# Transposes of x and of the output sum in halves, one half behind a step

## The chip, the cores and the metric

One NeuronCore of a Trainium2 chip runs the whole program. The metric is the time of one execution on the device in microseconds; 734.0 us is the median of three runs of the kernel before (733.72 to 735.02). TensorE multiplies, VectorE and ScalarE work elementwise, SyncE issues the DMAs, GpSimd prepares constants. Each engine has a queue of its own, worked off in order; they meet by semaphores.

## The reference, cut to what matters

```python
# x (2, 1024, 256), cond (2, 256), both f32
ae    = layernorm(cond, ln_g, ln_b)
xw    = gelu(ae @ w1 + b1) @ w2 + b2           # 256 x 8 and 256 x 8 per batch row
layer = base + einsum('bdr,bkr->bdk', x_a, x_b)
x     = x + x + einsum('btc,bco->bto', x, layer)     # called y below: 2x + x @ layer
h     = cond
for t in range(1024):                          # a chain: every step needs the one before
    h = tanh(h @ Wh + y[:, t] @ Wx + b)
    out[:, t] = y[:, t] + h
```

The weights Wh are large (a factor 5.885), so the products of a step keep two f16 parts of the weights and of h.

## The kernel before, in words

Channels lie on the 128 partitions: 256 channels are two halves of 128 (index m), two batch rows (b) are columns. A step's state has 128 x 4 values. Time goes in 32 blocks of 32 steps; a block has half A (16 steps, u = 0 to 15) and half B.

TensorE's `chain_step` is the core of a step. From h of step u it adds, into the sums for the next steps: eight products with h_pre, a first f16 version of h (lines 300 and 369); four with h_rnd, the f16 rounding, into `pre` (their first two let ScalarE start the next h_pre); four with h_lo, the f16 remainder, into `acc`. ScalarE then makes h_pre (line 573), p_f (579), h_rnd (581) and h_f (583) by tanh; VectorE makes h_lo = p_f - h_pre (743). `load_weights` (296) puts the first weight tile of each group into the array ahead of its wait.

What isn't on the chain is written by hand behind certain steps, in `half_steps` of each engine:

- `turn_out` (u=1, not in the very first half): TensorE transposes o_sum (128 partitions x 64, f32), the sum of y and h over the half before, to 64 rows x 128 in PSUM tile p_w; VectorE copies it to o_row at u=3 (`row_out`, 731), and SyncE stores that.
- `input_products` (u=2 to 4): six products a step that seed `pre` of the other half with y @ Wx + b; VectorE copies these seeds to `acc` in two steps (`seed`, 738).
- `turn_x` (half A, u=5): TensorE transposes 32 steps of x (128 x 128, f32) into p_w; VectorE takes it to x_f (`keep_x`, u=6, 694) and to two f16 parts (697, 701); SyncE refills x_in.
- `layer_products` (half A, five steps from LAYERS+1): 32 products of x and the layer into p_w. VectorE makes y from them (`finish_y`, 707) and its two f16 parts (712, 716).
- Clears of semaphores: two at u=6 (`clear_states`) and one at u=7, on TensorE's queue, ahead of what these steps add. `take` waits for a semaphore and clears it.

The constants set the steps: FILL 2 (6 in the first half), LAYERS 8, SEED 10.

Of the kernel before, what the change touches and what calls it, by code (L numbers as in the profile page):

```python
# [34 lines left out]
P = 128  # L35
# [5 lines left out]
COLS = NM * NB  # L41
BLOCK = 32
HALF = BLOCK // 2
# [3 lines left out]
A, B = 0, 1  # L47


def cond_recurrence(nc, x, cond, base, w1, b1, w2, b2, ln_g, ln_b, wx, wh, b, out):  # L50
    ctx = ExitStack()
    with ctx:
        def sb(name, shape, dt=F32):
            return ctx.enter_context(nc.sbuf_tensor(name, shape, dt))

        def pb(name, shape, dt=F32):
            return ctx.enter_context(nc.psum_tensor(name, shape, dt))

        def sem(name):
            return ctx.enter_context(nc.semaphore(name))  # L60


        ident = sb("ident", [P, P])
# [36 lines left out]
        x_in = sb("x_in", [P, P])  # L100
# [9 lines left out]
        o_sum = sb("o_sum", [P, HALF * COLS])  # L110
        o_row = sb("o_row", [HALF * COLS, P])
# [3 lines left out]
        acc = [pb(f"acc{par}", [P, 512]) for par in range(2)]  # L115
        pre = [pb(f"pre{half}", [P, NM, 512]) for half in range(2)]
        p_w = pb("p_w", [P, 512])
        p_f = pb("p_f", [P, 512])


# [48 lines left out]
        s_xload = sem("s_xload")  # L169
        s_xfree = sem("s_xfree")  # L170
        s_xturn = sem("s_xturn")
        s_xsplit = sem("s_xsplit")
        s_ymm = sem("s_ymm")
        s_ysplit = sem("s_ysplit")
        s_osum = sem("s_osum")
        s_oturn = sem("s_oturn")
        s_orow = sem("s_orow")
# [18 lines left out]
        def take(eng, s, n):  # L196

            eng.wait_ge(s, n)
            eng.sem_clear(s)
# [14 lines left out]

        MOST = (HALF - 1) * COLS

        FILL, FIRST_FILL, LAYERS, SEED = 2, 6, 8, 10

        def z_cols(half, u):
            at = (half * (HALF // 2) + u // 2) * COLS  # L220
# [68 lines left out]

        @block.tensor  # L290
        def _(pe):
            turned = [0]

            def load_weights(w):

# [9 lines left out]
            def turn_x():  # L305

                turned[0] += 1
                pe.wait_ge(s_xload, 16 * turned[0])
                nc.tensor.transpose(p_w[:, 0:P], x_in[:, :], ident[:, :]).then_inc(s_xturn, 1)  # L309

            def turn_out():

                take(pe, s_osum, 1)
                nc.tensor.transpose(p_w[0:HALF * COLS, 0:P], o_sum[:, :], ident[:, :]).then_inc(s_oturn, 1)  # L314

            def turn_last():

# [28 lines left out]
            def share(todo, n, k):  # L346

                return todo[k * n:(k + 1) * n]
# [8 lines left out]
            def clear_states(half):  # L357

                pe.sem_clear(s_hpre[half])
                pe.sem_clear(s_hrnd[half])  # L360
# [36 lines left out]
            def half_steps(half, first=False, last=False):  # L397


                for u in range(1 if first else 0, HALF):  # L400
                    if SEED <= u < SEED + 2 and not (last and half == B):
                        take(pe, s_seed[u % 2], 1)
                    if first and u < 3:
                        pe.wait_ge(s_seed[u % 2], 1)
                    chain_step(half, u, last=last and half == B and u == HALF - 1)
                    if first and 3 <= u < 5:
                        pe.sem_clear(s_seed[u % 2])
                    if u == 1 and not first:
                        turn_out()
                    fill = u - (FIRST_FILL if first else FILL)  # L410
                    if 0 <= fill < 3 and not (last and half == B):
                        if fill == 0 and half == B:
                            take(pe, s_ysplit, 1)
                        if first and fill == 0:
                            pe.wait_ge(s_layer, 2 * NB)
                            pe.wait_ge(s_yrest, 1)
                        filled = input_products(1 - half, share(INPUT, 6, fill))
                        if fill == 2:
                            filled.then_inc(s_fill, 1)
                    if u == 6 and not first:  # L420
                        clear_states(1 - half)
                    if u == 7 and not first:
                        pe.sem_clear(s_hlo[1 - half])
                    if half == A and not last:
                        if u == 5:
                            turn_x()
                        if u == LAYERS + 1:
                            take(pe, s_xsplit, 1)
                        if LAYERS < u <= LAYERS + 5:
                            begin, end = LAYER_SHARE[u - LAYERS - 1:u - LAYERS + 1]  # L430
                            product = layer_products(LAYER[begin:end])
                        if u == LAYERS + 5:
                            product.then_inc(s_ymm, 1)
# [19 lines left out]
            for k in range(NM):  # L453
                last = nc.tensor.transpose(acc[0][:, k * NB:(k + 1) * NB], cond_n[:, k * P:(k + 1) * P],
                                           ident[0:NB, 0:NB])
# [10 lines left out]
            for mo in range(NM):  # L466
                for k in range(NM):
                    last = nc.tensor.matmul(p_w[:, 256 + mo * NB:256 + (mo + 1) * NB], w1_f[:, k, mo * P:(mo + 1) * P],
                                            ae[:, k, :], start=k == 0, stop=k == NM - 1)
# [5 lines left out]
            for n, (q, k) in enumerate(W2_PIECES):  # L475
                if n == 2:
                    turn_x()
                for pw, ready in ((0, s_w2hi), (1, s_w2lo)):
                    pe.wait_ge(ready, n + 1 if n < len(W2_PIECES) - 1 else len(W2_PARTS))
                    for r in range(RANK):  # L480
                        c = 64 + (q * RANK + r) * 2 * NB
                        w = w2_s[:, pw, k, columns(q)].rearrange("p (d r) -> p r d", r=RANK)
                        last = nc.tensor.matmul(acc[0][:, c:c + 2 * NB], w[:, r, :],
                                                hid_s[:, k].rearrange("p s b -> p (s b)"),
                                                start=False, stop=True, skip_group_check=True)
# [24 lines left out]
            for bb in range(NB):  # L510
                rows = slice(bb * 4 * RANK, (bb + 1) * 4 * RANK)
# [41 lines left out]
            for bb in range(NB):  # L553
                rows = slice(bb * 4 * RANK, (bb + 1) * 4 * RANK)
# [131 lines left out]
        def _(dve):  # L686
            px = p_w[:, 0:P].rearrange("p (t m b) -> p m b t", m=NM, b=NB)

            turned = [1]
# [6 lines left out]
            def split_x_high():  # L696
                nc.vector.tensor_copy(x_s[:, 0], px).then_inc(s_own, 1)
# [30 lines left out]
            def row_out():  # L728
                take(dve, s_oturn, 1)
                take(dve, s_ofree, 1)  # L730
                nc.vector.tensor_copy(o_row[:, :], p_w[0:HALF * COLS, 0:P]).then_inc(s_orow, 1)

            def seed(half, par):

# [16 lines left out]
            def half_steps(half, first=False, last=False):  # L751
                for u in range(1 if first else 0, HALF):
                    chain_step(half, u)
                    if first and u == 1:
                        y_high0(B)
                        dve.wait_ge(s_yhi0, 2)
                        y_low0(B, s_yrest)
                    if first and 2 <= u < 2 + 2 * NB:
                        layer_low((u - 2) // NM, (u - 2) % NM)
                    if not first:  # L760
                        if u == 0:
                            dve.wait_ge(s_hkeep[half], 1)
                            sum_out(1 - half)
                        if u == 1:
                            dve.sem_clear(s_hf[1 - half])
                            dve.sem_clear(s_hkeep[1 - half])
                        if u == 2 and half == A:
                            keep_y()
                        if u == 3:
                            row_out()  # L770
                    if SEED - 1 <= u < SEED + 1 and not (last and half == B):

                        if u == SEED - 1:
                            take(dve, s_fill, 1)
                        dve.wait_ge(s_hkeep[half], u + 1)
                        seed(1 - half, (u - 1) % 2)
                    if half == B and not last and u == 0:
                        split_y_low()
                    if half == B or last:
                        continue  # L780
                    if u == 6:
                        keep_x()
                    if u == 7:
                        split_x_high()
                    if u == LAYERS:
                        split_x_low()
                    if u == LAYERS + 6:
                        finish_y()
                    if u == LAYERS + 7:
                        split_y_high()  # L790

            def y_to(dst, half):
# [4 lines left out]
            def y_high0(half):  # L797
                t = slice(half * HALF, (half + 1) * HALF)
                nc.vector.tensor_copy(cols(y_s[:, 0, t]), cols(y_new[:, t])).then_inc(s_yhi0, 1)
# [34 lines left out]
            for k in range(NM):  # L834
                last = nc.vector.tensor_scalar(ae[:, k, :], acc[0][:, k * NB:(k + 1) * NB], vec_c[:, 0, k:k + 1],
                                               vec_c[:, 1, k:k + 1], ALU.mult, ALU.add)
# [35 lines left out]
            for bb in range(NB):  # L872
                last = nc.vector.tensor_reduce(ab_f[:, :, bb, :], pab[:, :, bb].rearrange("p s (q r) -> p q r s", r=RANK),
                                               mybir.AxisListType.X, ALU.add)
# [64 lines left out]
```

## Time and profile before

| | |
|---|---|
| median of the runs | 734.0 us |
| profiled execution | 736.2 us, its span 734.4 us |
| TensorE busy, products and weight loads | 669.0 us (91%) and 632.0 us (86%) |
| ScalarE, VectorE busy | 500.0 us (68%), 282.5 us (38%) |
| DMA | 13 GB/s of HBM traffic over the span |
| the chain that ended last | PE 76%, ACT 15%, issue 5%, DMA 2% |

PE is TensorE's products, PEld its weight loads, DVE VectorE, ACT ScalarE. The chain that ended last follows the work back from the last instruction, at each step to what released it. The first 26 us are the prologue: loads, and the layer weights from cond. After it the slices of the span are all alike. A product is given with a modelled duration, most of it the way through the array, so products lie over each other in the rows: three products of "0.22" start about 0.027 apart and take 0.165 each.

### The profile page before, as it was taken

How to read it: one execution, taken by the hardware profiler on the slowest of the kernel's cores; microseconds unless marked ns; L12 is line 12 of the kernel's file. 1: busy time of each engine (PE TensorE's matmuls, PEld its weight loads, DVE VectorE, ACT ScalarE, POOL GpSimd, SP SyncE). 2: the span in 40 equal slices, each digit the busy share in tenths (PEclk: the TensorE clock that was granted, in tenths of full speed). 3: DMA queues.
4: the chain of work that ended last, by engine and by line, in shares of the span. 5: the costliest groups of instructions: out<-in, count | busy, mean ns of one | idle time of the engine just before them, and what ended most of it. 6: DMA issues, size and time to landing. Idle time of an engine off the chain costs nothing.

```text
span 734.4 us, 45930 instructions
## 1 busy us (share of the span) xinstructions
PE 669.0 (91%) x18809; PEld 632.0 (86%) x18809; DVE 282.5 (38%) x1548; ACT 500.0 (68%) x5151; POOL 6.2 (1%) x18
## 2 busy tenths in 40 slices
PE   6999999999999999999999999999999999999997
PEld 5888888888888888888888888888888888888886
DVE  6633333333333333333333333333333333333332
ACT  6666666666666666666666666666666666666665
POOL 3000000000000000000000000000000000000000
DMA  8000000000000000000000000000000000000000
GB/s 291 11 7 9 12 11 10 11 10 7 11 12 9 11 10 6 12 11 9 12 9 7 12 11 10 11 8 8 11 12 9 11 11 5 12 11 9 8 8 5
DMA packets 12261, 12.35 MB, mean 17 GB/s; under 512 B 1802, under 2 KB 11029, under 8 KB 12057
## 3 DMA queue, kind: packets, MB, share of 16 engines
q1 hardware_dynamic: 11979, 9.46, 4.3%
q8 instruction: 148, 2.42, 1.4%
q14 instruction: 56, 0.46, 0.2%
q0 software_dynamic: 64, 0.00, 0.0%
q10 hardware_dynamic: 14, 0.00, 0.0%
HBM read 7.36 MB, written 2.10 MB: 13 GB/s over the span
## 4 chain that ended last, share of the span: by engine, by line
PE 76%; ACT 15%; issue 5%; DMA 2%; SPq 1%; DVE 0%
PE acc L369 31%; PE acc L300 18%; ACT h_pre L573 15%; PE pre L369 8%; PE pre L300 6%; PE p_w L326 4%; PE pre L342 4%; PE p_w L314 3%; DMA wx_f<-wx_dram 2%; PE p_w L309 1%; PE pre L339 1%; SPq L230 1%; ACT lay_s L587 0%; PE pre L492 0%; SPq L240 0%
## 5 line engine op out<-in xcount | busy, mean ns | idle before, releaser
L573 ACT ACTIVATE h_pre<-pre 128x2 f16<-128x2 f32 x2046 | 240.7, 170 | 222.6 <-PE pre L369 220.7
L369 PEld LDWEIGHTS acc<-h_pre,wh_s 128*128 128x128 f16 x7161 | 275.7, 105 | 76.4 <-issue 60.3
L369 PE MATMUL acc<-h_pre,wh_s 128*128 128x2 f16 x7161 | 335.7, 166 | 0.0
L296 PEld LDWEIGHTS <-wh_s 128*128 128x128 f16 x3068 | 324.6, 106 | 12.1 <-DVE acc L738 0.4
L743 DVE TENSOR_TENSOR h_lo<-p_f,h_pre 128x4 f16<-128x4 f32 x1024 | 166.2, 162 | 436.2 <-ACT p_f L579 432.2
L369 PE MATMUL pre<-h_rnd,wh_s 128*128 128x2 f16 x3066 | 225.6, 166 | 0.0
L369 PE MATMUL acc<-h_lo,wh_s 128*128 128x2 f16 x3069 | 223.2, 165 | 0.0
L300 PE MATMUL acc<-h_pre,wh_s 128*128 128x2 f16 x1023 | 171.1, 167 | 54.6
L583 ACT ACTIVATE h_f<-acc 128x4 f32<-128x4 f32 x1023 | 186.3, 182 | 0.4 <-PE acc L369 0.4
L581 ACT ACTIVATE h_rnd<-acc 128x4 f16<-128x4 f32 x1021 | 172.5, 169 | 0.0
L300 PE MATMUL acc<-h_lo,wh_s 128*128 128x2 f16 x1023 | 167.4, 164 | 0.0
L300 PE MATMUL pre<-h_rnd,wh_s 128*128 128x2 f16 x1022 | 166.9, 163 | 0.0
L369 PEld LDWEIGHTS pre<-h_rnd,wh_s 128*128 128x128 f16 x3066 | 161.6, 105 | 0.0
L579 ACT ACTIVATE p_f<-acc 128x4 f32<-128x4 f32 x1022 | 161.5, 158 | 0.0
L369 PEld LDWEIGHTS acc<-h_lo,wh_s 128*128 128x128 f16 x3069 | 159.4, 104 | 0.1
L342 PE MATMUL pre<-y_s,wx_s 128*128 128x32 f16 x1024 | 59.8, 188 | 0.0
L326 PE MATMUL p_w<-x_s,lay_s 128*128 128x32 f16 x992 | 52.0, 188 | 0.0
L342 PEld LDWEIGHTS pre<-y_s,wx_s 128*128 128x128 f16 x1024 | 44.2, 104 | 0.1
L326 PEld LDWEIGHTS p_w<-x_s,lay_s 128*128 128x128 f16 x992 | 38.4, 104 | 0.0
L314 PE MATMUL p_w<-ident,o_sum 128*64 128x128 f32 x63 | 26.3, 418 | 0.0
L738 DVE COPY acc<-pre 128x32 f32<-128x32 f32 x128 | 25.4, 199 | 0.4 <-PE pre L353 0.4
L339 PE MATMUL pre<-ones,b_w 128*128 128x32 f16 x128 | 24.5, 193 | 0.0
(124 smaller groups left out, 214.5 us busy)
## 6 DMA issues: line engine op xcount, KB each, us to landing
w_f<-w_dram SPq DMA_DIRECT2D x8, 512.0 KB, 8.9
x_in<-x_dram SPq DMA_DIRECT2D x32, 64.0 KB, 2.4
out_dram<-o_row SPq DMA_DIRECT2D x63, 32.0 KB, 1.9
w_f<-w_dram SPq DMA_DIRECT2D x1, 256.0 KB, 4.4
base_f<-base_dram SPq DMA_DIRECT2D x1, 256.0 KB, 10.2
wh_f<-wh_dram SPq DMA_DIRECT2D x1, 256.0 KB, 11.7
wx_f<-wx_dram SPq DMA_DIRECT2D x1, 256.0 KB, 11.7
out_dram<-o_row SPq DMA_DIRECT2D x1, 30.0 KB, 2.2
```

Source lines behind the costliest of these rows:

```text
L296: nc.tensor.ldweights(w, tile_position=(0, 0))
L300: return nc.tensor.add_instruction(mybir.InstMatmult(name=nc.get_next_instruction_name(), engine=pe.engine, start_tensor_calc=False, stop_ ...
L314: nc.tensor.transpose(p_w[0:HALF * COLS, 0:P], o_sum[:, :], ident[:, :]).then_inc(s_oturn, 1)
L326: last = nc.tensor.matmul(py[:, mo, bb, :], lay_s[:, pw, bb, ki, mo * P:(mo + 1) * P], x_s[:, px, ki, bb, :], start=(bb, mo, ki, pw, px) = ...
L339: last = nc.tensor.matmul(dst, b_w[:, out_channels], ones[:, :], start=True, stop=True, skip_group_check=True)
L342: last = nc.tensor.matmul(dst, wx_s[:, pw, ki, out_channels], y_s[:, py, t, ki, :], start=False, stop=True, skip_group_check=True)
L369: return nc.tensor.matmul(dst, wh_s[:, pw, ki, mo * P:(mo + 1) * P], h[:, par, ki, :], start=False, stop=True, skip_group_check=True)
L573: nc.scalar.activation(h_pre[:, n % 2, m, :], src, func, scale=scale).then_inc(s_hpre[(n // HALF) % 2], 1)
L579: nc.scalar.activation(p_f[:, 0:COLS], src, func, scale=scale).then_inc(s_hf[half], 1)
L581: nc.scalar.activation(h_rnd[:, n % 2].rearrange("p m b -> p (m b)"), src, func, scale=scale).then_inc(s_hrnd[half], 1)
L583: nc.scalar.activation(h_f[:, (n - 1) % BLOCK, :], src, func, scale=scale).then_inc(s_hkeep[half], 1)
L743: nc.vector.tensor_sub(h_lo[:, par].rearrange("p m b -> p (m b)"), p_f[:, 0:COLS], h_pre[:, par].rearrange("p m b -> p (m b)")).then_inc(s ...
```

## The change

Both transposes are done as two transposes with half of the partitions each, every half in a step of its own. The halves of x are weights of 64 partitions x 128 columns; those of the output sum are 64 x 64. The output's go to a third quarter of p_w (p_o). New semaphores s_xpart and s_opart let the second half wait for the first. The output's halves come at u=1 and u=5, those of x at u=6 and u=7 (4 and 5 in the first half). LAYERS and SEED become 9 and 11. VectorE's `row_out` moves from u=3 to u=9 (half A) or 7 (half B and the last A), `keep_x` from 6 to 8, together with the high part of x (before at 7); y is finished and split high in one step.

```diff
-        FILL, FIRST_FILL, LAYERS, SEED = 2, 6, 8, 10
+        FILL, FIRST_FILL, LAYERS, SEED = 2, 6, 9, 11
...
-            def turn_out():
-
-                take(pe, s_osum, 1)
-                nc.tensor.transpose(p_w[0:HALF * COLS, 0:P], o_sum[:, :], ident[:, :]).then_inc(s_oturn, 1)
+            PART = [slice(0, P // 2), slice(P // 2, P)]
+
+            def turn_x_part(part):
+
+                if part == 0:
+                    turned[0] += 1
+                    pe.wait_ge(s_xload, 16 * turned[0])
+                if part == 1:
+                    pe.wait_ge(s_xpart, turned[0] - 1)
+                rows = PART[1 - part]
+                done = nc.tensor.transpose(p_w[:, rows], x_in[rows, :], ident[rows, rows])
+                done.then_inc(s_xturn if part == 1 else s_xpart, 1)
+
+            def turn_out_part(part):
+
+                if part == 0:
+                    take(pe, s_osum, 1)
+                    turned_out[0] += 1
+                else:
+                    pe.wait_ge(s_opart, turned_out[0])
+                channels = PART[part]
+                done = nc.tensor.transpose(p_o[0:HALF * COLS, channels], o_sum[channels, :], ident[channels, channels])
+                done.then_inc(s_oturn if part == 1 else s_opart, 1)
...
-                    if u == 1 and not first:
-                        turn_out()
+                    if u in (1, 5) and not first:
+                        turn_out_part(u // 5)
...
-                        if u == 5:
-                            turn_x()
+                        if u in ((4, 5) if first else (6, 7)):
+                            turn_x_part(u % 2 if first else u - 6)
...
-                        if u == 3:
+                        if u == (9 if half == A and not last else 7):
                             row_out()
...
-                    if u == 6:
+                    if u == 8:
                         keep_x()
-                    if u == 7:
                         split_x_high()
                     if u == LAYERS:
                         split_x_low()
                     if u == LAYERS + 6:
                         finish_y()
-                    if u == LAYERS + 7:
                         split_y_high()
```

## Rows read from the trace of the kernel before

**Rows 1.** Timeline, step 6 of a half B: start us, us, engine, line, work, [idle before].

```profile
349.63 0.16 PE L300 MATMUL acc<-h_pre,wh_s 128*128 128x2 f16 x1
...
349.86 0.16 PE L300 MATMUL pre<-h_rnd,wh_s 128*128 128x2 f16 x1
...
350.00 0.22 PE L369 MATMUL acc<-h_lo,wh_s 128*128 128x2 f16 x3
350.09 0.23 ACT L573 ACTIVATE h_pre<-pre 128x2 f16<-128x2 f32 x2 [0.21 <-PE pre L369]
350.21 0.10 PEld L296 LDWEIGHTS <-wh_s 128*128 128x128 f16 x1
...
350.32 0.16 PE L300 MATMUL acc<-h_pre,wh_s 128*128 128x2 f16 x1
```

**Rows 2.** Timeline of ScalarE, h_pre at u=1, 2 and at u=5, 6.

```profile
335.62 0.24 ACT L573 ACTIVATE h_pre<-pre 128x2 f16<-128x2 f32 x2 [0.21 <-PE pre L369]
...
336.32 0.24 ACT L573 ACTIVATE h_pre<-pre 128x2 f16<-128x2 f32 x2 [0.23 <-PE pre L369]
...
338.37 0.23 ACT L573 ACTIVATE h_pre<-pre 128x2 f16<-128x2 f32 x2 [0.21 <-PE pre L369]
...
339.10 0.24 ACT L573 ACTIVATE h_pre<-pre 128x2 f16<-128x2 f32 x2 [0.25 <-PE pre L369]
```

**Rows 3.** Both transposes by line: duration ns min/median/max, first and last start.

```profile
L309 PE MATMUL p_w<-ident,x_in x32: 454/454/456, 12.9 to 690.9; 128*128 128x128 f32 x32
L314 PE MATMUL p_w<-ident,o_sum x63: 416/418/419, 38.2 to 721.2; 128*64 128x128 f32 x63
```

**Rows 4.** Timeline around the transpose of x.

```profile
338.34 0.18 PEld L309 LDWEIGHTS p_w<-ident,x_in 128*128 128x128 f32 x1
...
338.37 0.18 PEld L296 LDWEIGHTS <-wh_s 128*128 128x128 f16 x1
...
338.87 0.17 PE L300 MATMUL pre<-h_rnd,wh_s 128*128 128x2 f16 x1
```

**Rows 5.** Timeline around a transpose of the output sum.

```profile
346.56 0.22 PE L369 MATMUL acc<-h_lo,wh_s 128*128 128x2 f16 x3
346.65 0.13 PEld L314 LDWEIGHTS p_w<-ident,o_sum 128*64 128x64 f32 x1
...
347.12 0.17 PE L300 MATMUL pre<-h_rnd,wh_s 128*128 128x2 f16 x1
```

**Rows 6.** Timeline of the prologue, f32 transposes of four rows, then work of 128.

```profile
3.92 0.58 PE L443 MATMUL acc<-ident,b_q 4*128 4x4 f32 x4
3.98 0.42 PEld L443 LDWEIGHTS acc<-ident,b_q 4*128 4x128 f32 x3
...
4.42 0.13 PEld L448 LDWEIGHTS pre<-ab_st,ident 128*128 128x128 f16 x2
```

**Rows 7.** Timeline of the prologue, from 128 rows to 32.

```profile
25.74 0.19 PE L353 MATMUL pre<-h_pre,wh_s 128*128 128x2 f16 x2
25.86 0.14 PEld L556 LDWEIGHTS pre<-ab_t 32*128 32x128 f16 x4
```

**Rows 8.** Timeline of the prologue, from 64 rows to 128.

```profile
24.15 0.45 PE L527 MATMUL p_w<-xa_s,ab_t 64*128 64x64 f16 x4
...
24.52 0.13 PEld L533 LDWEIGHTS acc<-ident 128*128 128x128 f16 x2
```

**Rows 9.** Timeline of VectorE: a pair at u=0, the row copy at u=3.

```profile
345.78 0.22 DVE L725 TENSOR_TENSOR o_sum<-y_cur,h_f 128x64 f32<-128x64 f32 x1
345.92 0.28 DVE L716 TENSOR_TENSOR y_s<-y_new,y_s 128x128 f16<-128x128 f32 x1
346.32 0.16 DVE L743 TENSOR_TENSOR h_lo<-p_f,h_pre 128x4 f16<-128x4 f32 x1
...
347.70 0.16 DVE L743 TENSOR_TENSOR h_lo<-p_f,h_pre 128x4 f16<-128x4 f32 x1 [0.54 <-ACT p_f L579]
...
347.92 0.28 DVE L731 COPY o_row<-p_w 64x128 f32<-64x128 f32 x1
```

More of the change, by code:

```diff
@@ L117, in cond_recurrence @@
         p_w = pb("p_w", [P, 512])
+        p_o = p_w[:, 2 * P:3 * P]
         p_f = pb("p_f", [P, 512])
@@ L171, in cond_recurrence @@
         s_xturn = sem("s_xturn")
+        s_xpart, s_opart = sem("s_xpart"), sem("s_opart")
         s_xsplit = sem("s_xsplit")
@@ L291, in _ @@
         def _(pe):
-            turned = [0]
+            turned, turned_out = [0], [0]
             def load_weights(w):
@@ L730, in row_out @@
                 take(dve, s_ofree, 1)
-                nc.vector.tensor_copy(o_row[:, :], p_w[0:HALF * COLS, 0:P]).then_inc(s_orow, 1)
+                nc.vector.tensor_copy(o_row[:, :], p_o[0:HALF * COLS, :]).then_inc(s_orow, 1)
             def seed(half, par):
```

## The prediction

> **What bounds the kernel now.** I read the stretch of one step first, then the steps at the transposes, then what the transposes cost, and last the prologue, where work of the new shape runs.
>
> A step is a loop over three engines [rows 1]. ScalarE makes h_pre (350.09), then p_f and h_rnd; VectorE makes h_lo from p_f; TensorE multiplies h_pre (eight products from 349.63), h_rnd (four from 349.86, whose first two release the next h_pre) and h_lo (four; 350.00 is the second). The last h_lo product starts at 350.00 + 0.22 - 0.165 = 350.06, and the next h_pre product at 350.32. A plain step is thus 0.69 us, 0.687 in the trace's time stamps, which are finer than the rows. Counting from a step's first product at T: h_rnd products at T+0.23, last h_lo product at T+0.43, next step at T+0.69. TensorE thus has some 0.23 us of room between steps, and side work is laid there. "PE 91%" hides this: TensorE waits in that room, and only what outlasts it costs time.
>
> The two transposes outlast it. The h_pre starts show 0.70 after the transpose of the output sum and 0.73 after that of x [rows 2]: 707 and 727 ns in the time stamps, 20 and 40 too long, and each next step is 680, 7 short. The transposes are 63 and 32 instructions [rows 3], of which 63 and 31 stand beside chain steps. A block of 32 steps has two of the output sum and one of x: 20+20+40-3x7 = 59 ns. (The block is 2 x (721.2-38.2)/62 = 22.03 us [rows 3], and 32 x 0.687 + 0.06 is 22.04.) That is all there is to win: 31 blocks x 59 ns = 1.8 us.
>
> **The change part by part.** *What a whole transpose takes.* From its weight load to the h_rnd products of the next step it takes 338.34 to 338.87 = 0.53 us for x [rows 4] and 346.65 to 347.12 = 0.475 us for the output sum [rows 5]. The two differ in weight columns alone (128 and 64): 0.053 us for 64 columns, so a load costs 0.053 (64 columns) or 0.107 (128). The eight products after it take 0.21, and 0.213 is left for streaming 128 f32 columns.
>
> *What a half takes.* A half of the output sum loads 64 columns and streams 64; a half of x still loads 128 columns, from half the rows. Loads of four rows and 128 columns also come every 0.11 us ((0.42-0.2)/2, [rows 6]), so fewer rows load no faster. Streaming halves to 0.107. So load to h_rnd products is 0.475-0.107 = 0.37 for the output half and 0.53-0.107 = 0.42 for the x half.
>
> *Where they land without any further cost.* The output half at u=1 loads at T+0.47, as the whole one does (its semaphore clear), that at u=5 at T+0.45: h_rnd products could start at T+0.84, and are due at T+0.69+0.23 = T+0.92. Hidden. The x half at u=7 has one clear before it: T+0.47+0.42 = T+0.89, hidden. The x half at u=6 stands behind two clears of TensorE's queue, and [rows 1] show that step in the other half: the next weight load comes at 350.21, T+0.58, where the last h_lo product was T+0.43. So T+0.58+0.42 = T+1.01 by unrounded numbers, 0.09 late.
>
> *The wait that comes with half the rows.* All work of the steps uses all 128 rows of the array. A half uses 64 (the instruction's row count), and the trace of before shows three changes of row count. From 128 rows to 32: the last product (two columns) starts at 25.74+0.19-0.165 = 25.765, the next load, whose condition (a ScalarE copy early in the prologue) has long been met, only at 25.86, 0.09 later [rows 7]; within one row count a load starts with the product before it, as 338.37 in [rows 4] lies under the transpose. From 64 to 128: last product at 24.15+0.45-0.24 = 24.36, next load at 24.52, 0.16 later, of which about 0.05 is its 64 columns [rows 8]; no wait stands before it in the code. From 4 rows f32 to 128: the last transpose's load starts at 3.98+2x0.11 = 4.20 and takes 0.11, the next load comes at 4.42 [rows 6], 0.10 later. So the array is emptied at a change: 0.09 to 0.11 us after the last product's stream. The whole transpose of the output sum also changes a size (64 columns, all rows) and shows nothing of this: its load starts 0.035 us after the last h_lo product (346.56+0.055 to 346.65) [rows 5]. I take 0.09 for every half, in and out, from the nearest two rows; the low end is 0 (as in rows 5), the high end 0.11.
>
> The Trainium skill states the same in "TensorEngine Tiling (Array Packing)", section "Key Properties": changing the tiling mode, not just the tile, drains the TensorE. [Rows 6 to 8] agree; [rows 5] do not, if 64 columns alone count as another mode. [...]
>
> *Halves with that wait.* Going in, a load may start at the last h_lo product + 0.09 = T+0.52. Coming out, the first chain load, which in before lies under the transpose (338.37 beside 338.34, [rows 4]), comes 0.09 after the stream and takes 0.03 (the spacing of products with a load each: 0.21 for eight) before its product: +0.12.
> - Output half: 0.52+0.37+0.12 = T+1.01 against 0.92: 0.095 late (unrounded). The step is lengthened by 0.095, and 7 ns come back after it.
> - x half at u=6, in a step already 0.095 late from u=5: last h_lo at T+0.52, load at T+0.61 (later than the clears), h_rnd products at 0.61+0.42+0.12 = T+1.16 against 0.92+0.095: 0.145 late. The x half at u=7 meets the same: 0.145.
> - A block: half A, u=1: 0.088; u=5 to 7: 0.095+0.145+0.145-0.007 = 0.378; half B: 2 x 0.088. Sum 0.64, of which 0.059 was there before: +0.58.
> - 30 blocks x 0.58 = 17.5 us; three halves without x (the first half B, both of the last block): 3 x (0.176-0.013) = 0.5; first half A, with x at u=4 and 5: about 0.1. Together +18 us.
>
> *The rest.* VectorE gets pairs in one step: x_f and x_s (u=8), the row copy and the low part of x (u=9), y_new and y_s (u=15). The row copy with its two clears starts 0.21 after h_lo [rows 9]. The nearest pair in before is o_sum and y_s: y_s (128x128, 0.28) starts at 345.92, 0.14 after o_sum (0.22), and the next h_lo starts on time at 346.32 [rows 9]. A copy thus follows 0.08 before the one ahead ends; the row copy and the low part hold VectorE until 0.21+0.2+0.2 = 0.61 after h_lo, and the next h_lo is due at 0.69: no charge. If each held the engine for its full 0.28, u=9 would be 0.08 late and u=8 0.02: 0.1 a block, 3 us, within the range. Layer products, their semaphores and the seeds move together by one step and meet the same neighbours. Of the DMAs that SyncE issues, x_in's reload starts two steps later and has 30 left; the store of o_row starts four or six steps later and has ten or more to the next row copy's use. The new waits of the second halves are for work of TensorE a step or more old; behind them stands the whole chain, but they are met. All cost nothing.
>
> Sum: the profiled execution took 736.2 us (span 734.4 and 1.8 around it), 2.2 above the median of the runs, 734.0. It would become 754.2, the median **752**.
>
> **Rivals.**
> 1. *No emptying; only the clears before u=6 count.* The block loses 59 ns and gets 90-7 = 83: +24 ns, x30 = +0.7, the output halves of the end -0.04: 734.6 us. For it: [rows 5], a transpose with another size and no wait, 63 times. Against it: [rows 6 to 8], each with the row count changed.
> 2. *The other side, faster: everything is hidden.* The x half at u=6 would have to be ready by T+0.92, load and stream in 0.12 instead of 0.21 after the clears, or the clears start earlier. Then the 59 ns go: 734.0-1.85 = 732.1 us. It decides at 0.12 us. Against it: the load time that doesn't fall with rows [rows 6] and the load at T+0.58 [rows 1].
> 3. *Emptying for the x halves only,* the output halves behaving as the whole one does in [rows 5]. x halves: u=6 0.58+0.42+0.12 against 0.92: 0.21 late, u=7 0.145, -0.007: 0.35; minus 0.059: +0.29 x30: 742.7 us.
> 4. *The change doesn't do what it says,* in that the halves stream as long as the whole (four passes not shortened): with rival 1 each x half is then 0.1 later and the output halves 0.02: about +0.25 a block, 742 us.
>
> **How the numbers follow.** Forecast 73%; rival 1 12%, rival 2 6%, rival 3 6%, rival 4 2%, a longer emptying 1%. With 0.11 instead of 0.09 in and out, six halves a block give +0.24 x31 = 7.4 us more, so the forecast's own range is 749 to 759, most of it below 758; with rival 3 at the bottom the range is 742 to 758. About 0.2% (1.5 us) is what a measurement of this kernel can tell from no change: faster by more is rival 2 (1.85 us), 0.06; within is rival 1 (0.6 us), 0.12; slower is all the rest, 0.82.
>
> **What would show it.** In the changed kernel's trace: chain loads after a half should start 0.09 or more after its stream, not beside it; the h_pre spacing after u=1 and u=5 should be 0.78, after u=6 and u=7 0.83, all others 0.68 to 0.69. The x load at u=6 should stand 0.09 behind the last h_lo product or at T+0.58, whichever is later. If the spacing after the output halves is 0.69, the emptying is not there for them; if that after u=6 alone is longer, at 0.78, rival 1 holds; if none is longer, rival 2. A late h_lo of VectorE at u=9, 10 or the next half's u=0 would show the pairs mis-costed.

## The result, and the profile after

The changed kernel takes 750.26 us (749.5 to 751.92), the kernel before 734.0: 2.1% longer, the ratio 1.0214 [1.0203, 1.0225]. 752.0 was forecast, in a range of 742 to 758. The profiled execution of after took 749.5 us, its span 747.7.

Two lines of the page of after, its costliest groups (busy us, mean ns of one, idle time of the engine before them), and above them one of the page of before, show that the halves are there and that the load of the chain's next weights is what waits: the engine sits idle for 30.3 us ahead of it where it was 12.1.

```profile
L296 PEld LDWEIGHTS <-wh_s 128*128 128x128 f16 x3068 | 324.6, 106 | 12.1 <-DVE acc L738 0.4
...
L298 PEld LDWEIGHTS <-wh_s 128*128 128x128 f16 x3068 | 319.0, 104 | 30.3 <-issue 0.4
...
L334 PE MATMUL p_w<-ident,o_sum 64*64 64x64 f32 x126 | 39.3, 312 | 0.0
```

The stretch to read is half A, u=5 to 7, where one half of the output sum and both halves of x follow each other. Timeline of after (start us, us, engine, line, work, [idle before]); it answers to [rows 4, 5]:

```profile
342.99 0.22 PE L390 MATMUL acc<-h_lo,wh_s 128*128 128x2 f16 x3
343.07 0.23 ACT L594 ACTIVATE h_pre<-pre 128x2 f16<-128x2 f32 x2 [0.21 <-PE pre L390]
343.13 0.13 PEld L334 LDWEIGHTS p_w<-ident,o_sum 64*64 64x64 f32 x1
...
343.38 0.10 PEld L298 LDWEIGHTS <-wh_s 128*128 128x128 f16 x1
...
343.61 0.17 PE L302 MATMUL pre<-h_rnd,wh_s 128*128 128x2 f16 x1
...
343.75 0.22 PE L390 MATMUL acc<-h_lo,wh_s 128*128 128x2 f16 x3
343.84 0.23 ACT L594 ACTIVATE h_pre<-pre 128x2 f16<-128x2 f32 x2 [0.29 <-PE pre L390]
343.89 0.18 PEld L323 LDWEIGHTS p_w<-ident,x_in 64*128 64x128 f32 x1
...
344.19 0.10 PEld L298 LDWEIGHTS <-wh_s 128*128 128x128 f16 x1
...
344.43 0.17 PE L302 MATMUL pre<-h_rnd,wh_s 128*128 128x2 f16 x1
...
344.65 0.24 ACT L594 ACTIVATE h_pre<-pre 128x2 f16<-128x2 f32 x2 [0.35 <-PE pre L390]
344.70 0.18 PEld L323 LDWEIGHTS p_w<-ident,x_in 64*128 64x128 f32 x1
...
345.00 0.10 PEld L298 LDWEIGHTS <-wh_s 128*128 128x128 f16 x1
...
345.47 0.23 ACT L594 ACTIVATE h_pre<-pre 128x2 f16<-128x2 f32 x2 [0.35 <-PE pre L390]
```

Read it half by half. The last h_lo product starts at 342.99 + 0.22 - 0.165 = 343.045, the half's load at 343.13, 0.09 behind it. The chain's next load stood 0.03 behind the load of the whole transpose of x, under its stream [rows 4]; here it comes 0.25, 0.30 and 0.30 behind the halves' loads, after their streams. And h_pre starts 0.77, 0.81 and 0.82 apart where a plain step has 0.69; ScalarE's idle time before it grows from 0.21 to 0.35 with PE named as releaser, so it is TensorE that is late.

In the finer time stamps, as medians over the blocks: the step after each output half is 768 ns, those after the x halves are 813, the step after the last late one 679 or 680, all others 687. VectorE's pairs (u=8, 9, 15) lengthen no step. A block of 32 steps takes 22.520 us against 22.033, +0.487 us. From the first h_pre of the chain to the last it is 719.35 us against 703.81, +15.5: 31 blocks of 0.487 are 15.1, and 0.4 lie in four steps that are late in a single block each (948 ns once, 847 to 866 three times). The remaining 0.8 of the 16.3 between the medians is not placed; prologue and end differ by more than that from run to run (the first h_pre comes at 24.0 to 26.7 us in the profiles of this case).

### The profile page after: what moved, and what is told of

Read it like the earlier page. It is cut to its first block, busy times and chain, and to the rows that moved or that the text cites. A ratio compares the mean times of both kernels' runs of the same rounds, so it can differ in the third digit from the quotient of the medians.

```text
span 747.7 us, 46118 instructions
## 1 busy us (share of the span) xinstructions
PE 692.8 (93%) x18903; PEld 639.8 (86%) x18903; DVE 284.3 (38%) x1548; ACT 499.7 (67%) x5151; POOL 6.2 (1%) x18
## 4 chain that ended last, share of the span: by engine, by line
PE 80%; ACT 13%; issue 4%; DMA 1%; DVE 1%; SPq 1%
PE acc L390 32%; PE acc L302 19%; ACT h_pre L594 13%; PE pre L390 9%; PE pre L302 5%; PE p_w L347 4%; PE p_w L334 4%; PE pre L363 4%; PE p_w L323 2%; DMA w_f<-w_dram 1%; PE pre L360 1%; SPq L232 0%; DVE w_s L862 0%; ACT w_s L654 0%; PE pre L513 0%
## 5 line engine op out<-in xcount | busy, mean ns | idle before, releaser
L298 PEld LDWEIGHTS <-wh_s 128*128 128x128 f16 x3068 | 319.0, 104 | 30.3 <-issue 0.4
L334 PE MATMUL p_w<-ident,o_sum 64*64 64x64 f32 x126 | 39.3, 312 | 0.0
```

Of the source, the lines that this page charges most:

```text
L298: nc.tensor.ldweights(w, tile_position=(0, 0))
L334: done = nc.tensor.transpose(p_o[0:HALF * COLS, channels], o_sum[channels, :], ident[channels, channels])
```

## The experiments

Theory: TensorE is emptied whenever a load needs another mode of the array than the one before (by mode I mean how many rows and columns of the array a product takes), and that, in and out, is what the halves cost. Rivals: the additional instructions themselves cost it, the semaphore clears do, or the waits are peculiar to the place.

### Dummy products in plain steps

Four variants of the kernel before put three small f16 products (two columns streamed, results used by nobody) behind the step's last product, so ahead of the next step's first load, at three steps of half B, 96 places in all. Only the rows and columns of their weights differ:

```diff
+                    if half == B and u in (5, 8, 13):
+                        for rows, cols in ((128, 128), (128, 128), (128, 128)):    # d_full
+                        #                  (64, 128), (64, 128), (64, 128)         d_rows_same
+                        #                  (64, 128), (128, 128), (64, 128)        d_rows_alt
+                        #                  (128, 64), (128, 128), (128, 64)        d_cols_alt
+                            nc.tensor.matmul(p_w[0:cols, 384:386], wh_s[0:rows, 0, 0, 0:cols], ones[0:rows, 0:2], ...)
```

> The kernel before, with three small f16 products (2 columns, 128 rows x 128 weight columns, to an unused part of p_w) added behind u=5, 8 and 13 of every half B: 96 places. Every theory: three loads of 0.027 us end at T+0.54 of a 0.69 us step, hidden; 734.0 us, h_pre spacing 0.69 at these places. If it is longer, added products as such cost, and the next three kernels have to be read against it.

Measured 734.95 us beside 734.74 of before, one run each. Three products of the chain's own mode disappear in the room of the step: no step is longer than in before.

> The same three products, all with 64 rows: two changes a place instead of four. Emptying at a change: loads from T+0.52, three of 0.027, chain load at T+0.69, h_rnd products at T+0.93: 0.006 late, 734 to 735.5 us. Rival (64-row work is slow by itself, not the change): slower than the mixed kernel, which has two such products a place against three here.

Measured 735.67 us beside the same 734.74. Timeline of d_rows_same:

```profile
392.76 0.22 PE L369 MATMUL acc<-h_lo,wh_s 128*128 128x2 f16 x3
...
392.91 0.16 PEld L426 LDWEIGHTS p_w<-ones,wh_s 64*128 64x128 f16 x3
...
393.08 0.10 PEld L296 LDWEIGHTS <-wh_s 128*128 128x128 f16 x1
```

One change in and one out, for three products: the first dummy loads 93 ns after the last h_lo product started, the other two follow 15 and 39 ns apart, the chain's load comes 90 ns after the last dummy product started. The step is 694 ns, the next 679: all of it lies in the room. From the first h_pre to the last it is 703.82 us against 703.81, so the 0.9 us between the two single runs are not the chain's.

> The same three products at the same 96 places, the first and third with 64 rows. Emptying at a change of row count: four changes a place; load at T+0.52, then 0.64, 0.76, chain load 0.87, h_rnd products at T+1.11 instead of 0.92: 0.19 late, 96 x 0.18 = +17 us, about 751 us. Rival (no emptying, the changed kernel is slow because half-row f32 transposes are long in themselves): as with 128 rows, 734.0 us.

Measured 752.74 us, +18.0. The same number of products, but four changes instead of two. Timeline of d_rows_alt:

```profile
378.68 0.22 PE L369 MATMUL acc<-h_lo,wh_s 128*128 128x2 f16 x3
...
378.83 0.34 PEld L426 LDWEIGHTS p_w<-ones,wh_s 64*128 64x128 f16 x3
...
379.18 0.10 PEld L296 LDWEIGHTS <-wh_s 128*128 128x128 f16 x1
```

The three loads take 0.34 from the first's start to the last's end, each about 0.104 long, so they stand 0.117 apart, where products of one mode stand 0.027 apart: each change costs 0.09. The step is 873 ns: (873 - 687 - 7) x 96 = 17.2 us. This settles that it is the change of the row count, not the work and not the place.

> The same three products, the first and third with 64 weight columns and all 128 rows. If only a change of row count empties the array: hidden, 734.0 us. If a change of column count does too: as the mixed-row kernel, about 751 us (the whole transpose of the output sum, with 64 columns, would then have to be an exception).

Measured 757.38 us, +22.6. Timeline of d_cols_alt:

```profile
380.58 0.22 PE L369 MATMUL acc<-h_lo,wh_s 128*128 128x2 f16 x3
...
380.73 0.39 PEld L426 LDWEIGHTS p_w<-ones,wh_s 128*64 128x64 f16 x3
...
381.13 0.10 PEld L296 LDWEIGHTS <-wh_s 128*128 128x128 f16 x1
```

Of the two outcomes that were expected, this is the one in which 64 columns count as another mode too. The loads are 0.140, 0.119 and 0.141 apart, so leaving a product of 64 columns takes 0.024 longer than leaving one of 64 rows. Then why did the whole transpose of the output sum, 64 columns as well, show nothing [rows 5]?

### What is different about a transpose of 64 columns

Three variants, again of the kernel before and at the same 96 places:

```diff
+                    if half == B and u in (5, 8, 13):
+                        nc.tensor.transpose(p_w[0:64, 384:512], ident[:, 0:64], ident[:, :])       # d_f32_turn
+                        nc.tensor.matmul(p_w[0:64, 384:512], ident[:, 0:64], ident[:, :], ...)     # d_f32_plain, instead
+                        for cols in (64, 128, 64):                                                 # d_cols_long, instead
+                            nc.tensor.matmul(p_w[0:cols, 384:512], wh_s[:, 0, 0, 0:cols], wh_s[:, 0, 1, 0:P], ...)
```

> The kernel before, with one more whole f32 transpose (weights of 128 rows x 64 columns, 128 columns of the identity streamed) ahead of the step's first load at u=5, 8 and 13 of half B, 96 in all; its result is used by nobody. Theory 'a transpose of all 128 rows changes no mode, whatever its columns': its load stands 0.00 to 0.04 us behind the last product of h_lo, as the transpose of the output sum does before [rows 5], and what it streams is hidden: 734.0 to 736.0 us. Rival 'any load of 64 columns empties TensorE': load 0.09 behind, some 0.17 us late in each of 96 places, 750 us.

Measured 734.22 us beside 734.21, one run each: 96 more whole f32 transposes cost nothing, and the chain from the first h_pre to the last is 703.85 us against 703.81.

> The same 96 places and the same operands as d_f32_turn, but an ordinary f32 product instead of a transpose: two loads and two streams for one. Theory 'an ordinary product of 64 columns empties TensorE, a transpose of all rows does not': its load stands 0.09 us behind the last product of h_lo and the chain's load is held up behind it as well; 0.25 us (a half in full_rows) to 0.36 us (with 0.11 more to stream) late in each place, 758 to 769 us. Rival 'the length of the stream decides, 128 columns hide it': load at once, the second stream alone late, about 0.17 us in each place, 750 us or less.

Measured 777.24 us, +43.0: emptied, as the theory says, but dearer than its range. Timelines of d_f32_turn and, below it, of d_f32_plain, the same operands:

```profile
391.40 0.22 PE L369 MATMUL acc<-h_lo,wh_s 128*128 128x2 f16 x3
391.45 0.13 PEld L425 LDWEIGHTS p_w<-ident 128*64 128x64 f32 x1
...
391.48 0.13 PEld L296 LDWEIGHTS <-wh_s 128*128 128x128 f16 x1
```

```profile
413.00 0.22 PE L369 MATMUL acc<-h_lo,wh_s 128*128 128x2 f16 x3
...
413.15 0.28 PEld L425 LDWEIGHTS p_w<-ident 128*64 128x64 f32 x2
...
413.76 0.10 PEld L296 LDWEIGHTS <-wh_s 128*128 128x128 f16 x1 [0.33 <-issue]
```

The transpose loads with the last h_lo product (391.40 + 0.055) and the chain's load lies under it. The ordinary product loads 0.09 behind it and lets the chain's load come only 0.61 later: two loads of 0.053, two streams of 0.213 and 0.084 to empty are 0.616. The range was missed because its upper end took a half of full_rows and added 0.11 for two streams that are 64 columns longer each, 128 columns at the f16 rate; 128 f32 columns take 0.213, as in the whole transpose.

> d_cols_alt (f16 products of 64, 128 and 64 weight columns at three steps of half B) with 128 columns streamed by each instead of 2. Theory 'an ordinary product of 64 columns empties TensorE whatever it streams': the loads stand as far apart as in d_cols_alt, 0.12 to 0.14 us, plus up to 0.05 us each for the longer stream; 757 to 772 us. Rival 'only short streams show the emptying': the three are hidden as in d_full, 734 to 737 us.

Measured 785.96 us: the rival (a long stream hides it) falls. The loads are 0.103 further apart than in d_cols_alt for 126 more columns, not the 0.05 expected: 3 x 0.103 x 96 = 29.7 us, and the run is 28.6 us above d_cols_alt's.

So the kind decides: an ordinary product of 64 weight columns, f16 or f32, empties TensorE; an f32 transpose of 64 columns and 128 rows does not; one of 64 rows does. The Trainium skill has a rule that fits this: in "TensorEngine Tiling (Array Packing)", "Gotcha 2: Feature Incompatibilities", column tiling and the transpose mode for f32 input exclude each other. If so, an f32 transpose of 64 columns can't be in a mode of 64 columns; the two timelines above agree, 0.00 against 0.09 us ahead of the load, though they show the wait and not the mode.

### The change in parts

full_rows is the changed kernel with its halves computed over all 128 rows, as ordinary f32 products with half of the identity's columns:

```diff
-                done = nc.tensor.transpose(p_w[:, rows], x_in[rows, :], ident[rows, rows])
+                done = nc.tensor.matmul(p_w[:, rows], x_in[:, :], ident[:, rows], start=True, stop=True, ...)
-                done = nc.tensor.transpose(p_o[0:HALF * COLS, channels], o_sum[channels, :], ident[channels, channels])
+                done = nc.tensor.matmul(p_o[0:HALF * COLS, channels], o_sum[:, :], ident[:, channels], start=True, stop=True, ...)
```

> The changed kernel with its halves, steps, semaphores and VectorE order, but each half contracted over all 128 rows (an ordinary f32 product with 64 columns of the identity as the moving operand), so no change of row count. Emptying theory: the output halves are hidden (load 0.11, stream 0.11: h_rnd products at T+0.90 against 0.92), the x halves late for their longer load alone (0.21+0.11: about 0.20 at u=6 behind the two clears, 0.08 at u=7): h_pre spacing 0.69 behind output halves, 0.88 and 0.76 behind x halves, about 740 us. Rival (two transposes instead of one, or the moved VectorE work, cost the 16 us): no faster than the changed kernel, 750 us or more.

Measured 778.84 us, ratio 1.0607 [1.0591, 1.0623]: a clear miss, and at first sight against the theory. Timeline of full_rows, u=5 (output) and u=6 (x):

```profile
379.44 0.22 PE L390 MATMUL acc<-h_lo,wh_s 128*128 128x2 f16 x3
...
379.58 0.29 PEld L334 LDWEIGHTS p_w<-ident,o_sum 128*64 128x64 f32 x2
...
380.36 0.22 PE L390 MATMUL acc<-h_lo,wh_s 128*128 128x2 f16 x3
380.42 0.50 PEld L323 LDWEIGHTS p_w<-ident,x_in 128*128 128x128 f32 x2
...
380.69 0.26 PEld L298 LDWEIGHTS <-wh_s 128*128 128x128 f16 x1
```

The two halves are late for different reasons. The x half is not emptied: it loads at once (380.36 + 0.055) and the chain's load lies under its streams; but it is two loads of 128 columns and two streams ("x2"), and that is 0.246 late by itself. The output half, 64 columns and no transpose, is emptied and doubled: 0.246 late as well. So full_rows does not test the theory as it was meant to: by its number it falls on the rival's side, by its trace the x half alone, with all rows and columns, agrees with the theory. The expectation did not have the price of either; d_f32_plain, run after it, shows the two together on other operands.

x_only is the changed kernel with the output sum turned whole at u=1; clears_moved is the changed kernel with its semaphore clears at u=8 and 9 instead of 6 and 7:

```diff
-                    if u in (1, 5) and not first:
-                        turn_out_part(u // 5)
+                    if u == 1 and not first:
+                        turn_out()                  # x_only: whole, into p_o
```

```diff
-                    if u == 6 and not first:
+                    if u == 8 and not first:        # clears_moved; the next one from 7 to 9
```

> The changed kernel with the output sum transposed whole at u=1 as before, x in halves. Emptying theory: spacing 0.71 behind u=1, 0.69 behind u=5, about 0.88 behind u=6 (the step is not late any more, so the two clears set the load, T+0.58), 0.81 behind u=7: +0.28 us a block over before, about 742.6 us. If the output halves' cost had another source (VectorE, the added wait), the time would stay nearer 750.

Measured 743.73 us, ratio 1.0125 [1.0109, 1.0140], 1 us from what was expected. With x alone in halves it is 9.2 us above before (734.56). Here the clears do count: the step before isn't late, the two clears end behind the last h_lo product, and the x half loads 0.15 behind it (timeline of x_only):

```profile
365.86 0.22 PE L395 MATMUL acc<-h_lo,wh_s 128*128 128x2 f16 x3
...
366.07 0.18 PEld L323 LDWEIGHTS p_w<-ident,x_in 64*128 64x128 f32 x1
```

The steps are 887 and 813 ns, 0.20 and 0.126 late; rival 3 had 0.21 and 0.145. So about 2 of the 9 us (30 x 74 ns) are the clears', which the changed kernel doesn't pay.

> The changed kernel with the clears of TensorE's queue moved from u=6 and 7 to u=8 and 9, away from the x halves. Emptying theory: no gain, since the load waits for the array (0.09 after the last h_lo product) longer than for the clears: 750.3 us, spacing behind u=6 still 0.81. Rival (the clears before the x half cost): faster by 30 x 0.08 us or so, 748 us.

Measured 749.98 us, ratio 1.0212 [1.0196, 1.0227], the changed kernel's own within both intervals, and the step behind u=6 is 813 ns as there. With an output half at u=5 the clears cost nothing.

no_clear is the kernel before with s_osum waited for by a rising count rather than waited for and cleared:

```diff
-                take(pe, s_osum, 1)
+                sums[0] += 1
+                pe.wait_ge(s_osum, sums[0])
```

> The kernel before, with the wait for the output sum counted up instead of cleared, so that TensorE's queue has no clear ahead of the transpose. If the clear is what starts that load 0.035 us behind the last h_lo product, the load moves to the product itself and the step behind u=1 loses most of its 20 ns: 63 x 0.013 = 0.8 us, 733.2 us. Otherwise 734.0 us.

Measured 733.99 us, ratio 0.9995 [0.9986, 1.0004]: no difference by the times. Its trace has the step after the output transpose at 687 ns in place of 707, and a block of 22.007 us in place of 22.033. The 20 ns there were the clear's, and so were the 0.035 us of [rows 5]: without it the load starts with the last h_lo product. From the first h_pre to the last it is 702.97 us in place of 703.81; 31 x 0.026 = 0.8 us is under what the times resolve.

### The cut that changes no mode

If the emptying is all, x should be cut by channels: 64 weight columns, all 128 rows, still a transpose. Both pieces then come out on partitions 0 to 63, and VectorE has to move the second; it keeps x and its high part in two copies each, and takes the low part from x_f instead of from PSUM.

```diff
-                done = nc.tensor.transpose(p_w[:, rows], x_in[rows, :], ident[rows, rows])
+                done = nc.tensor.transpose(p_x[part], x_in[:, PART[part]], ident[:, :])
 # p_x = [p_w[0:P // 2, 0:P], p_w[0:P // 2, 3 * P:4 * P]], at u=5 and 6; turn_out whole at u=1, s_osum counted; clears at u=8, 9
-                nc.vector.tensor_copy(cols(x_f[:, :, :, :]), p_w[:, 0:P]).then_inc(s_xfree, 1)
+                nc.vector.tensor_copy(cols(x_f[0:P // 2, :, :, :]), p_x[0])
+                nc.vector.tensor_copy(cols(x_f[P // 2:P, :, :, :]), p_x[1]).then_inc(s_xfree, 1)
```

> The changed kernel with its pieces cut the other way: x is turned in two pieces of 64 weight columns and all 128 rows (at u=5 and 6, the second to partitions 0 to 63 of another part of the bank, VectorE moving it to partitions 64 to 127), the output sum whole at u=1; the two groups of semaphore clears stand at u=8 and 9, and the output sum's semaphore is counted, not cleared. Theory 'what the halves cost is the emptying, and a transpose of all 128 rows empties nothing': no step longer than 0.687 us for a turn, so the block loses the 0.059 us that the whole transposes and the clear cost before [rows 2], 31 times 0.059 = 1.8 us off the 734.2 us of before: 732.4 us, 732 to 733.5. Rival 'any piece of 64 columns or a second turn costs': a block of 22.03 us or more, 734 us or more; rival 'VectorE's two more copies stand in h_lo's way': steps u=8 and 9 of half A longer than 0.687 us.

Measured 733.35 us beside 734.62 of before, ratio 0.9985 [0.9976, 0.9994]: faster than both kernels, than before by a little. Timeline of col_turns at u=5 and 6:

```profile
380.19 0.22 PE L384 MATMUL acc<-h_lo,wh_s 128*128 128x2 f16 x3
380.24 0.13 PEld L323 LDWEIGHTS p_w<-ident,x_in 128*64 128x64 f32 x1
...
380.27 0.13 PEld L299 LDWEIGHTS <-wh_s 128*128 128x128 f16 x1
380.28 0.23 ACT L588 ACTIVATE h_pre<-pre 128x2 f16<-128x2 f32 x2 [0.21 <-PE pre L384]
...
380.96 0.23 ACT L588 ACTIVATE h_pre<-pre 128x2 f16<-128x2 f32 x2 [0.21 <-PE pre L384]
```

Each piece loads with the last h_lo product, the chain's load lies under it, h_pre keeps 0.68 to 0.69. A block takes 21.980 us in the median: the 0.053 us against before are nearly the whole 0.059 that the transposes and the clear cost there. Of the 1.6 us that 31 blocks make, the times show 1.3. The whole transpose of x was too long for the room by its 128 columns of load; cut by columns, it fits. VectorE's additional work is nearly hidden, but not quite: the low part of x takes 0.36 us in place of 0.27, and the step behind u=10, next to it, has 693 ns in the median. In two blocks of the profile the row copy or the low part starts late and holds up h_lo, and that step takes 960 and 1040 ns; two other steps take 813 and 1114. So this one profile's chain is only 0.51 us shorter than that of before, 703.30 against 703.81. What made these four steps late is not shown.

## Why the prediction came out

**The mechanism, right.** Emptying at each change of the row count, in and out, was read from three places of the prologue [rows 6 to 8]; d_rows_same against d_rows_alt shows it in the chain. 0.09 was taken for the way in; 0.093 to 0.094 was measured. 0.09 was taken for the way out; 0.084 is left behind f32 halves when load and stream are taken off, 0.090 was measured behind f16 products.

**The loads and streams, right.** A half of the output sum takes 0.053 + 0.107, then 0.084: its load and the chain's are 0.240 to 0.245 apart, where 0.25 was reckoned. The four-row transposes [rows 6] had said that fewer rows load no faster; the x half's load and the chain's are 0.293 to 0.298 apart, which is 0.107 + 0.107 + 0.084. Rival 4 falls.

**The lateness, mis-sized.** This is the step that missed: 0.095 and 0.145 were forecast, 0.081 and 0.126 came, so a block gains 0.487 instead of 0.58, and +18 us became +16. For an output half it is small excesses that add up, most of them on the way out: 1.015 after the step's first product was forecast for the h_rnd products, 1.003 was measured. For the x half there is a second reason. I gave the whole lateness of a step on to its last h_lo product; but in a late step the products follow one another without waiting for their inputs (h_rnd to the last h_lo product 0.186 instead of 0.195), and the h_lo product was only 0.073 late, where the step before was 0.081. That makes 0.008 of the 0.019. The forecast's +18 us stands nearer to the +16.3 than its sum earned: the blocks make 15.1, and the other 1.2, single late steps and what is not placed, were in no term. That is luck.

**The clears, right by the case.** In the changed kernel they end before the emptying does, as the sum had it (343.89 is 0.09 behind the last h_lo product, and clears_moved has the same step); in x_only, rival 3's kernel, they come last. Rivals 1 and 2 needed a half without emptying; every one of the 188 halves loads 0.093 us or more behind the last h_lo product.

**The low end from [rows 5], wrongly explained.** The prediction left open whether 64 columns count as another mode and let a free output half (rival 3) stand at the bottom of the range. The row was no counter-example: an f32 transpose of 64 columns and all rows is not emptied (d_f32_turn), and an output half has 64 rows. With that known, rival 3 has no ground.

**VectorE's pairs, DMAs, the moved steps: right,** at nothing: in the medians over the blocks every step without a half is 687 ns, or 679 to 680 behind a late one.

## What to carry to other kernels

Before cutting work on TensorE into smaller pieces, ask which array mode the pieces run in: a piece with fewer rows, or an ordinary product with 64 columns, between products of 128 x 128 costs 0.18 us here, in and out, more than the half stream that it saves (0.107). Cut an f32 transpose by its weight columns and keep all rows. In a loop whose steps leave some room, compare the whole stay of a piece with that room, not its busy time.

## What the runs showed of the hardware

- Emptying takes 0.09 us at a change of 128 to 64 rows or back, and is paid per change, not per product: loads of three products of 64 rows stand 0.015 and 0.039 apart, with one of 128 rows among them 0.117. In 96 places the first adds nothing to the chain (703.82 us against 703.81), as its two changes fit the room of a step, and the second +18.0 us. Leaving an ordinary product of 64 columns took 0.024 more.
- An f32 transpose with 64 weight columns and all rows isn't emptied (734.22 us with 96 more of them); an ordinary product of the same operands is, and passes them twice (777.24 us).
- 128 streamed columns take 0.107 us in f16 (256 take 0.213 in the prologue of before, line 462; 126 took 0.103 in d_cols_long), 0.213 in an f32 transpose, twice 0.213 in an ordinary f32 product. The views give a granted clock of 1.0, which is the level of 2.4 GHz, for all profiles; but no trace of this case holds a record of the clock, so these rates stand for the one level that the runs had.
